# Half-row stage of a two-layer kernel: DVE, ACT and GpSimd order, and the home of the row turns

## The chip, the cores and the metric

The kernel runs on one core of a Trainium2 chip. Its engines work side by side and meet by semaphores: TensorE (PE, its weight loads are listed as PEld), VectorE (DVE), ScalarE (ACT), GpSimd (POOL) and SyncE (SP), which issues most of the DMAs. The metric is the time of one execution on the device in microseconds (us), as the median of several runs.

## What the kernel computes

Two layers on x of shape (2, 512, 512), all in fp32 accuracy. The change lies in layer 0, which adds attention and a gated feed-forward part of the same normed input:

```python
xn = layernorm(x)
# attention: 32 query heads of 16, 8 key/value heads, rotary positions
scores = einsum('bhsd,bhtd->bhst', rope(q), repeat(rope(k), 4)) / sqrt(16)
scores = where(causal, scores, -inf)
out = einsum('bhst,bhtd->bhsd', softmax(scores), repeat(v, 4)) @ w_o
# feed-forward, hidden width 1792, each weight scaled by a rank-4 product
lin(x, w, su, sv) = einsum('bsh,oh->bso', x, w * (su @ sv))
ffn = lin(silu(lin(xn, gate_w, ...)) * lin(xn, up_w, ...), down_w, ...)
x = x + attention + ffn
```

Layer 1 (a second attention with sigmoid weights, and a second gated feed-forward part with low-rank additions) follows and is not touched.

## The kernel before

An fp32 product is made of three passes with operands split into a high and a low part (`three_pass`, L52 to L54): high x high, low x high, high x low.

The stage at hand (`attention_stage`) runs the gate and up products of the feed-forward part and the attention scores together. It has 224 steps, 16 for each of the 14 chunks of 128 hidden columns. In steps 4 to 211 TensorE works on half rows: a matmul that uses rows 0 to 63 and one that uses rows 64 to 127 run at the same time. In a step there are three such pairs of products (`pe_half`, L884), and at its end usually one pair of score matmuls.

The attention part goes over 16 head groups (2 batches x 8 key/value heads) with a period of 12 steps. For a group, "maxima" are scores with query rows on partitions (ten pieces, L1224); DVE adds the mask and takes the row maxima into `rmax` (L1161, and a small read of the accumulator). A period later the same scores come again with keys on partitions (ten "key pieces", L1250) with the row's minus maximum as one more stack row, so ACT can take the exponential at once (L1116). One more period later the value matmuls follow (L1264, 32 small ones on full rows).

Between maxima and key pieces stands the row turn. DVE writes the negated maxima into `negm` (`negate`, L1173), TensorE transposes them in two halves into a PSUM bank (`minus_max_low`, L1232, and `minus_max_high`, L1237), ACT copies the row out (L1099) and a DMA puts it into the query stack (L1105). Odd rows are turned in relative step 8 of the period, even rows in relative step 1 of the next.

PSUM has eight banks. Three hold the gate and up products. Three form the ring `wide`: maxima pieces, row turns and factor products (`su @ sv` of the next weights, L833) take its banks in order. Two form the ring `narrow`: key pieces and values. A unit may use a bank when the user three (or two) places before it is done, and TensorE waits for that (`Ring.free`).

For each chunk DVE multiplies factor product and raw weights into `w_eff` (`dve_combine`, L843), in two halves; ACT makes the high part (`act_hi`, L213) and GpSimd the low part (`pool_lo`, L217). For each product DVE makes the gated value (L284, behind a tanh of ACT, L277) and the hidden value (L290). Four pieces of the factors of later chunks and five of the next stage's are split into high and low here too (ACT; DVE at L774 and L141).

Each engine runs its own list in order. The lists are written by loops over the steps; a table (`PIECE_AT`, `LR0_LO_AT` and the like) says in which step a piece of work is placed, and the order of the `if`s its place within the step.

Of the kernel before, what the change touches and what calls it, by code (L numbers as in the profile page):

```python
# [15 lines left out]
ALU = mybir.AluOpType  # L16
# [879 lines left out]
ODD_ROWS_END, EVEN_ROWS_FROM = 8, 6  # L896
# [60 lines left out]
LR0_HI_AT, LR0_LO_AT = {9: 0, 22: 1, 38: 2, 54: 3}, {12: 0, 24: 1, 41: 2, 55: 3}  # L957
LRD0_PARTS = [slice(CH0 * P, CH0 * P + D)] + [slice(448 * n, 448 * (n + 1)) for n in range(4)]
LRD0_HI_AT, LRD0_LO_AT = {106: 0, 112: 1, 122: 2, 156: 3, 161: 4}, {108: 0, 115: 1, 124: 2, 158: 3, 163: 4}
# [5 lines left out]
def attention_stage(nc, e, d):  # L965
    with ExitStack() as ctx:
# [9 lines left out]
        rmax = sb("row_max", [P, 2, REP, 2])  # L976
        negm = sb("minus_max", [P, 2, 72])
# [6 lines left out]
        neg_done, neg_mm, neg_copied = sem("minus_max_ready"), sem("minus_max_mm_low_high"), sem("minus_max_copied")  # L984
# [13 lines left out]
        wide = Ring(e.bank[3:6], [(e.rope_products, 16), (up.eff[0], 1), (up.eff[1], 1)])  # L998
# [72 lines left out]
        def gpsimd(pool):  # L1071
# [20 lines left out]
        def scalar(act):  # L1092
            def minus_max_row(g, half):

                r, slot = rows_of(g)
                act.wait_ge(neg_mm, 4 * g + 2 * half + 2)
# [29 lines left out]
            for step in range(STEPS):  # L1126
# [10 lines left out]
                for k in range(2):  # L1137
                    if factor_at(step - 2 - 2 * k) and factor_at(step - 2 - 2 * k)[1] == k:
                        up.act_hi(act, *factor_at(step - 2 - 2 * k))
# [11 lines left out]
        def vector(dve):  # L1151
            def maxima(g, p):
                dve.wait_ge(s1_mm, PIECES * g + p + 1)
                if p == 0 and g >= 1:
                    dve.wait_ge(neg_done, 2 * g)
                at = 0
                for i, h in MAX_PIECES[p]:
# [5 lines left out]
                                             accum_out=rmax[:, 1 - i % 2, h, i // 2:i // 2 + 1]).then_inc(reduced, 1)  # L1163

            def negate(g, half):

                dve.wait_ge(reduced, NJ * REP * g + (NJ * REP if half else ODD_ROWS_END))
# [1152 lines left out]
```

## Time and profile before

| | us |
|---|---|
| median of 3 runs | 650.91 (650.9 to 651.13) |
| the profiled execution | 651.92 |
| its span in the trace | 650.2 |
| TensorE busy | 631.7 (97%) |
| DVE busy | 420.5 (65%) |
| ACT busy | 295.5 (45%) |
| GpSimd busy | 244.1 (38%) |

The half-row stage lies between about 51 and 312 us of the span. In the chain of work that ended last TensorE has 88% and DVE 7%. A busy share of TensorE is not a share of its peak: starts of matmuls are measured, their ends are modelled, and neighbours overlap. So a gap is best read as the distance between two starts.

### The profile page before, as it was taken

The page shows a single profiled execution, that of the slowest core. Times are in us where ns is not written, and L with a number is a line of the kernel's source. Part 1 is how long each engine was busy: PE and PEld are TensorE (multiplying, and loading weights), DVE is VectorE, ACT ScalarE, POOL GpSimd, SP SyncE. Part 2 cuts the span into 40 slices and gives each one's busy share as a digit, 9 for nine tenths or more (in the row PEclk, how much of TensorE's full clock was granted, in tenths as well). Part 3 has the DMA queues.
Part 4 walks back from the last instruction along what each step waited for, and adds up shares of the span by engine and source line. Part 5 has one row for each costly group of instructions (what it writes and reads, how often), then busy time and mean ns, then how long its engine had stood idle before and what let it go on. Part 6 is the DMA issues. An engine that isn't in the chain of part 4 may idle for free.

```text
span 650.2 us, 11301 instructions
## 1 busy us (share of the span) xinstructions
PE 631.7 (97%) x4136; PEld 511.5 (79%) x4136; DVE 420.5 (65%) x990; ACT 295.5 (45%) x558; POOL 244.1 (38%) x243
## 2 busy tenths in 40 slices
PE   8998999999999999998999999999999999999998
PEld 7887776777767767776888888888888888888886
DVE  6957877767787777772478663486655655646502
ACT  4333465545565555554345154264434344443321
POOL 4697332233322333322244448312244323323442
PEclk9999999999999999999999999999999999999999
DMA  9358343343433333111446502301101011112011
GB/s 338 139 164 216 65 113 89 102 95 102 95 80 81 81 69 82 50 56 44 135 153 196 173 4 55 112 0 34 33 33 66 33 33 33 33 34 81 11 54 65
DMA packets 24478, 55.78 MB, mean 86 GB/s; under 512 B 4068, under 2 KB 5320, under 8 KB 23432
## 3 DMA queue, kind: packets, MB, share of 16 engines
q1 hardware_dynamic: 23624, 54.74, 28.7%
q8 instruction: 33, 0.54, 0.4%
q10 hardware_dynamic: 800, 0.33, 0.2%
q14 instruction: 21, 0.17, 0.1%
HBM read 43.39 MB, written 11.54 MB: 84 GB/s over the span
## 4 chain that ended last, share of the span: by engine, by line
PE 88%; DVE 7%; issue 3%; DMA 1%; ACT 0%; SPq 0%; POOL 0%; ACTq 0%; DVEq 0%
PE bank L52 18%; PE bank L54 18%; PE bank L53 18%; PE bank L884 18%; PE bank L1264 6%; PE bank L1224 4%; DVE bank L1161 3%; PE bank L1250 1%; DVE up_w_eff L843 1%; PE bank L108 1%; DVE row_max L1161 1%; PE bank L344 1%; DMA x<-in_x 1%; PE bank L180 1%; PE bank L1232 1%
## 5 line engine op out<-in xcount | busy, mean ns | idle before, releaser
L884 PE MATMUL bank<-x0T_lo,up_w_hi 64*128 64x512 f32 x416 | 158.1, 411 | 0.0
L1161 DVE CUSTOM_DVE_ANT_0 bank<-bank,mask 128x512 f32<-128x512 f32 (+3 forms) x256 | 122.0, 510 | 52.2 <-PE bank L1224 50.7
L884 PE MATMUL bank<-x0T_hi,up_w_hi 64*128 64x512 f32 x416 | 135.1, 406 | 3.9 <-DVE hidden L290 1.9
L884 PE MATMUL bank<-x0T_hi,up_w_lo 64*128 64x512 f32 x416 | 130.6, 394 | 0.0
L1116 ACT ACTIVATE probs<-bank 128x512 f32<-128x512 f32 x160 | 93.7, 599 | 54.5 <-PE bank L1250 54.0
L1078 POOL TENSOR_SCALAR_AFFINE_SELECT probs<-probs 128x512 f32<-128x512 f32 x64 | 41.8, 654 | 158.4 <-ACT probs L1116 158.3
L382 POOL TENSOR_TENSOR down_h_lo<-hidden,down_h_hi 128x512 fp32r<-128x512 f32 x49 | 63.9, 1307 | 85.4 <-ACT down_h_hi L377 85.4
L217 POOL TENSOR_TENSOR up_w_lo<-up_w_eff,up_w_hi 128x512 fp32r<-128x512 f32 x50 | 68.3, 1372 | 38.9 <-ACT up_w_hi L213 38.7
L884 PEld LDWEIGHTS bank<-x0T_hi,up_w_hi 64*128 64x128 f32 x416 | 71.5, 187 | 11.2 <-issue 6.0
L884 PEld LDWEIGHTS bank<-x0T_lo,up_w_hi 64*128 64x128 f32 x416 | 76.2, 188 | 3.9 <-issue 0.2
L52 PE MATMUL bank<-down_w_hi,down_h_hi 128*128 128x512 f32 (+1 forms) x202 | 78.6, 389 | 0.0
L53 PE MATMUL bank<-down_w_hi,down_h_lo 128*128 128x512 f32 (+1 forms) x202 | 78.3, 388 | 0.0
L884 PEld LDWEIGHTS bank<-x0T_hi,up_w_lo 64*128 64x128 f32 x416 | 71.9, 187 | 3.4
L377 ACT ACTIVATE down_h_hi<-hidden 128x512 fp32r<-128x512 f32 x50 | 31.6, 631 | 89.4 <-PE bank L54 89.4
L1224 PE MATMUL bank<-k_stack,q_stack 48*128 48x512 f32 (+3 forms) x256 | 65.8, 316 | 1.5 <-DVE up_w_eff L843 1.5
L1250 PE MATMUL bank<-q_stack,k_stack 49*128 49x512 f32 x160 | 65.3, 408 | 0.1
L284 DVE SCALAR_TENSOR_TENSOR up_gated<-up_tanh,bank 128x512 f32<-128x512 f32 x50 | 34.2, 684 | 36.7 <-ACT up_tanh L277 36.7
L1224 PEld LDWEIGHTS bank<-k_stack,q_stack 48*128 48x128 f32 x256 | 47.3, 186 | 10.4 <-issue 5.5
L290 DVE SCALAR_TENSOR_TENSOR hidden<-up_gated,bank 128x512 f32<-128x512 f32 x50 | 34.2, 685 | 23.9 <-PE bank L54 22.9
L1816 POOL TENSOR_SCALAR_AFFINE_SELECT weights_T<-weights_T 128x128 f32<-128x128 f32 x32 | 9.9, 311 | 93.4 <-ACT weights_T L1808 93.4
L53 PEld LDWEIGHTS bank<-down_w_hi,down_h_lo 128*128 128x128 f32 x202 | 38.0, 188 | 7.8
L52 PEld LDWEIGHTS bank<-down_w_hi,down_h_hi 128*128 128x128 f32 x202 | 38.0, 188 | 7.8
(189 smaller groups left out, 1424.9 us busy)
## 6 DMA issues: line engine op xcount, KB each, us to landing
w_raw<-in_w_gate_up SPq DMA_DIRECT2D x25, 512.0 KB, 4.2
w_raw<-in_w_down SPq DMA_DIRECT2D x25, 256.0 KB, 3.0
q_stack<-q_hi SPq DMA_DIRECT2D x32, 128.0 KB, 3.3
att<-att_T SPq DMA_DIRECT2D x16, 256.0 KB, 2.2
lr_raw<-in_lr SPq DMA_DIRECT2D x1, 2048.0 KB, 12.4
q_hi<-rope_hi SPq DMA_DIRECT2D x8, 256.0 KB
q_lo<-rope_lo SPq DMA_DIRECT2D x8, 256.0 KB
q_stack<-q_lo SPq DMA_DIRECT2D x16, 128.0 KB, 3.6
```

Of the source, the lines that this page charges most:

```text
L52: pe.matmul(out, w_hi, m_hi, start=first, stop=False, skip_group_check=True)
L53: pe.matmul(out, w_lo, m_hi, start=False, stop=False, skip_group_check=True)
L54: return pe.matmul(out, w_hi, m_lo, start=False, stop=last, skip_group_check=True)
L217: pool.tensor_tensor(self.half(self.w_lo[:, o % 2], k), self.half(self.w_eff, k), f32(self.half(self.w_hi[:, o % 2], k)), ALU.subtract).th ...
L382: pool.tensor_tensor(self.h_lo[:, k % 2, :], self.hid[:, o, b * S:(b + 1) * S], f32(self.h_hi[:, k % 2, :]), ALU.subtract).then_inc(self.h ...
L884: mm = pe.matmul(self.product_bank(o, b, k)[:, :], w[rows, o % 2, c, k, :], x[b][rows, c, :], start=begins and at == 0, stop=not begins an ...
L1078: pool.affine_select(out=diag, in_=diag, compare_op=ALU.is_ge, fill=0.0, base=0, pattern=[[0, REP], [1, P]], channel_multiplier=-1).then_i ...
L1116: act.activation(pt[:, block_of(g, j, i), :, :], narrow.bank(("keys", g, p))[:, :].rearrange("p (h s) -> p h s", h=REP), ACT.Exp).then_inc ...
L1161: dve.tensor_tensor_reduce(out=own, in0=own, in1=e.mask[:, S - w:S], scale=1.0, scalar=NEG, op0=ALU.add, op1=ALU.max, accum_out=rmax[:, 1 ...
L1224: mm = pe.matmul(max_ring(g, p).bank(("maxima", g, p))[:, at:at + w], qst[K, slot, h, i * P:(i + 1) * P], kst[K, slot, 0:w], start=(n == 0 ...
L1250: pe.matmul(narrow.bank(("keys", g, p))[:, :], kst[K, slot, j * P:(j + 1) * P], qst[K, slot, :, i * P:(i + 1) * P], start=True, stop=True) ...
L1264: last = pe.matmul(bank[32 * h:32 * (h + 1), j * P:], e.v[:, b, j, kv, :], pt[:, own, h, :], start=(j == 0), stop=(j == NJ - 1), skip_grou ...
```

## The change

- The sign: DVE's `negate` and its tile go. TensorE turns the maxima themselves (`rmax`, now 72 columns wide), and ACT's copy of the row has `scale=-1.0`. DVE's first and seventh maxima piece of a group wait until the former group's turn has read `rmax`.
- The bank: the row turns take their bank from `narrow` (with key pieces and values) and no longer from `wide`. `wide` starts with another of its three banks.
- DVE: the combine of a chunk's first half comes in the step of its factor product (one step earlier), both combines ahead of the hidden products; the hidden product of the second batch comes one step later; low parts of factors come behind the hidden products, and most of them in other steps.
- ACT and GpSimd: the high and low parts of the last chunk's second half come two steps earlier on ACT and three on GpSimd, the low part of its first half one step earlier. One tanh at the start comes two steps earlier, one factor copy four steps earlier.

The core of the diff:

```diff
-GATE_TANH_AT = {(0, 1): 14, (CH0 - 2, 1): 208}
+GATE_TANH_AT = {(0, 1): 12, (CH0 - 2, 1): 208}
+LAST_FACTORS_AT = 16 * (CH0 - 2) + 1
+HI_AFTER, LO_AFTER, LAST_HI_AFTER, LAST_LO_AFTER = (2, 4), (3, 5), (2, 2), (2, 2)
...
-LR0_HI_AT, LR0_LO_AT = {9: 0, 22: 1, 38: 2, 54: 3}, {12: 0, 24: 1, 41: 2, 55: 3}
+LR0_HI_AT, LR0_LO_AT = {9: 0, 22: 1, 38: 2, 50: 3}, {12: 0, 30: 1, 42: 2, 54: 3}
...
-        wide = Ring(e.bank[3:6], [(e.rope_products, 16), (up.eff[0], 1), (up.eff[1], 1)])
+        wide = Ring([e.bank[4], e.bank[5], e.bank[3]], [(up.eff[0], 1), (up.eff[1], 1), (e.rope_products, 16)])
...
-                wide.place(("minus_max", g, half), neg_copied, 2 * g + half + 1)
+                narrow.place(("minus_max", g, half), neg_copied, 2 * g + half + 1)
...
-                    if factor_at(step - 3 - 2 * k) and factor_at(step - 3 - 2 * k)[1] == k:
-                        up.pool_lo(pool, *factor_at(step - 3 - 2 * k))
+                    own = factor_at(step - (LAST_LO_AFTER if step >= LAST_FACTORS_AT else LO_AFTER)[k])
+                    if own and own[1] == k:
+                        up.pool_lo(pool, *own)
...
-                act.activation(negrow[:, half, :], wide.bank(("minus_max", g, half))[0:2 * REP, 0:P],
-                               ACT.Copy).then_inc(neg_copied, 1)
+                act.activation(negrow[:, half, :], narrow.bank(("minus_max", g, half))[0:2 * REP, 0:P],
+                               ACT.Copy, scale=-1.0).then_inc(neg_copied, 1)
...
                 if p == 0 and g >= 1:
-                    dve.wait_ge(neg_done, 2 * g)
+                    dve.wait_ge(row_mm, 4 * g - 2)
+                if p == ODD_PIECES and g >= 1:
+                    dve.wait_ge(row_mm, 4 * g)
...
-                dve.tensor_scalar(negm[:, half, 0:2 * REP], rmax[:, half].rearrange("p h x -> p (h x)"), -1.0, None,
-                                  ALU.mult).then_inc(neg_done, 1)
...
-                if step in LR0_LO_AT:
-                    part = LR0_LO_AT[step]
-                    dve.wait_ge(e.lr0_lo, part + 2)
-                    factor_low(dve, e, LR0_REST[part], 1, part + 2)
...
                 for o, b in halves(step - 1):
                     up.dve_gate(dve, o, b)
+                if factor_at(step - 1) and not in_products(step - 1):
+                    up.dve_combine(dve, *factor_at(step - 1))
+                if factor_at(step) and in_products(step):
+                    up.dve_combine(dve, *factor_at(step))
                 for o in range(CH0):
                     for b in range(B):
-                        if step == UP_HIDDEN_AT.get((o, b), 16 * o + 8 * b + 8):
+                        if step == UP_HIDDEN_AT.get((o, b), 16 * o + 9 * b + 8):
                             up.dve_hidden(dve, o, b)
-                if factor_at(step - 1):
-                    up.dve_combine(dve, *factor_at(step - 1))
+                if step in LR0_LO_AT:
+                    part = LR0_LO_AT[step]
+                    dve.wait_ge(e.lr0_lo, part + 2)
+                    factor_low(dve, e, LR0_REST[part], 1, part + 2)
...
             def minus_max_low(g, half):
-                pe.wait_ge(neg_done, 2 * g + half + 1)
-                wide.free(pe, ("minus_max", g, half))
-                pe.transpose(wide.bank(("minus_max", g, half))[0:72, 0:64], negm[0:64, half, :],
-                             e.ident[0:64, 0:64]).then_inc(neg_mm, 1)
+                pe.wait_ge(reduced, NJ * REP * g + (NJ * REP if half else ODD_ROWS_END))
+                narrow.free(pe, ("minus_max", g, half))
+                pe.transpose(narrow.bank(("minus_max", g, half))[0:72, 0:64], rmax[0:64, half, :],
+                             e.ident[0:64, 0:64]).then_inc(row_mm, 1)
```

DVE at the start of the stage, before: the end of the fifth maxima piece of group 0 (bank4), a low part of the factors (`lr0`), a hidden product, the sixth piece (bank6), the sign change.

```order
L1161 ISA bank4,row_max<-bank4,mask 128x256
L1161 ISA row_max 128x1
L774 SCALAR_TENSOR_TENSOR lr0<-lr0,factor_signs,lr0_raw 128x768
L290 SCALAR_TENSOR_TENSOR hidden0<-up0_gated,bank1 128x512
L1161 ISA bank6,row_max<-bank6,mask 128x256
L1161 ISA row_max 128x1
L1161 ISA bank6,row_max<-bank6,mask 128x256
L1161 ISA row_max 128x1
L1172 MEMSET minus_max 128x2x64
L1173 TENSOR_SCALAR minus_max<-row_max 128x8
```

The same place now:

```order
L1169 ISA bank5,row_max<-bank5,mask 128x256
L1169 ISA row_max 128x1
L290 SCALAR_TENSOR_TENSOR hidden0<-up0_gated,bank1 128x512
L774 SCALAR_TENSOR_TENSOR lr0<-lr0,factor_signs,lr0_raw 128x768
L1169 ISA bank6,row_max<-bank6,mask 128x256
L1169 ISA row_max 128x1
L1169 ISA bank6,row_max<-bank6,mask 128x256
L1169 ISA row_max 128x1
L284 SCALAR_TENSOR_TENSOR up0_gated<-up0_tanh,bank2 128x512
```

Hidden and low part have changed places, the sign change is gone, and a gated value has come up from behind the eighth piece.

DVE from the ninth maxima piece of group 4 (steps 64 to 67), before: hidden, ninth piece (bank3), tenth piece (bank5), sign change, the two combines, the first piece of group 5 (bank4).

```order
L290 SCALAR_TENSOR_TENSOR hidden0<-up0_gated,bank0 128x512
L1161 ISA bank3,row_max<-bank3,mask 128x384
...
L1161 ISA bank3,row_max<-bank3,mask 128x128
...
L1161 ISA bank5,row_max<-bank5,mask 128x384
...
L1161 ISA bank5,row_max<-bank5,mask 128x128
...
L1173 TENSOR_SCALAR minus_max<-row_max 128x8
L843 SCALAR_TENSOR_TENSOR up0_w_eff<-bank4,w_raw 128x512
L843 SCALAR_TENSOR_TENSOR up0_w_eff<-bank3,w_raw 128x512
L1161 ISA bank4,row_max<-bank4,mask 128x512
```

The same place now:

```order
L1169 ISA bank4,row_max<-bank4,mask 128x384
...
L1169 ISA bank4,row_max<-bank4,mask 128x128
...
L843 SCALAR_TENSOR_TENSOR up0_w_eff<-bank5,w_raw 128x512
L290 SCALAR_TENSOR_TENSOR hidden0<-up0_gated,bank0 128x512
L1169 ISA bank3,row_max<-bank3,mask 128x384
...
L1169 ISA bank3,row_max<-bank3,mask 128x128
...
L843 SCALAR_TENSOR_TENSOR up0_w_eff<-bank4,w_raw 128x512
L1169 ISA bank5,row_max<-bank5,mask 128x512
```

The first combine and the hidden product stand between the ninth and the tenth piece.

TensorE at the odd row turn of group 7 (step 99), before: the second factor product (bank3), the first half of the turn (bank4), products, the second half.

```order
L833 MATMUL bank3<-lr0 128x256 [waits maxima]
L833 MATMUL bank3<-lr0 128x256
L1232 MATMUL bank4<-ident,minus_max 72x64 [waits up0_low_half_eff,minus_max_ready]
L884 MATMUL bank0<-x0T_hi,up0_w_hi 128x512
L884 MATMUL bank1<-x0T_lo,up0_w_hi 128x512
L884 MATMUL bank0<-x0T_hi,up0_w_lo 128x512
L884 MATMUL bank2<-x0T_hi,up0_w_hi 128x512 [waits up0_hidden_ready,up0_w_lo_ready]
L1237 MATMUL bank4<-ident,minus_max 72x64 [waits minus_max_mm_low_high]
```

And now:

```order
L833 MATMUL bank5<-lr0 128x256 [waits maxima]
L833 MATMUL bank5<-lr0 128x256
L1228 MATMUL bank6<-ident,row_max 72x64 [waits exp_done,maxima]
L884 MATMUL bank0<-x0T_hi,up0_w_hi 128x512
L884 MATMUL bank1<-x0T_lo,up0_w_hi 128x512
L884 MATMUL bank0<-x0T_hi,up0_w_lo 128x512
L884 MATMUL bank2<-x0T_hi,up0_w_hi 128x512 [waits up0_hidden_ready,up0_w_lo_ready]
L1233 MATMUL bank6<-ident,row_max 72x64 [waits row_max_mm_low_high]
```

TensorE's sequence is the same; the turn's bank is one of the two key banks, and it waits for maxima and an exponential in place of the sign change and a combine.

## Rows read from the trace of the kernel before

**Rows 1.** The page's busy times: us, share of the span, instructions.

```profile
PE 631.7 (97%) x4136; PEld 511.5 (79%) x4136; DVE 420.5 (65%) x990; ACT 295.5 (45%) x558; POOL 244.1 (38%) x243
```

**Rows 2.** TensorE's waits, 50 to 312 us: total, times, longest.

```profile
PE bank L1232 <- DVE minus_max L1173: 4.6, 5, 1.4
...
PE bank L1232 <- DVE up_w_eff L843: 1.6, 4, 0.4
PE bank L1224 <- DVE up_w_eff L843: 1.5, 3, 0.5
```

**Rows 3.** Chain of waits: start, us, what; four of sixteen value blocks.

```profile
84.31 2.29 PE bank L1264 x32
...
129.59 2.29 PE bank L1264 x32
...
143.44 2.36 PE bank L1264 x32
...
295.67 2.29 PE bank L1264 x32
```

**Rows 4.** Timeline at the start: start, us, engine, line, operation [idle before].

```profile
59.32 1.01 DVE L774 SCALAR_TENSOR_TENSOR lr<-lr,factor_signs,lr_raw 128x768 fp32r<-128x768 f32 x1
60.25 0.68 DVE L290 SCALAR_TENSOR_TENSOR hidden<-up_gated,bank 128x512 f32<-128x512 f32 x1
...
61.07 0.47 PE L884 MATMUL bank<-x0T_hi,up_w_hi 64*128 64x512 f32 x1 [1.85 <-DVE hidden L290]
...
59.41 3.15 POOL L557 TENSOR_TENSOR down_h_lo<-rope_sum,down_h_hi 64x1024 fp32r<-64x1024 f32 x1
```

**Rows 5.** Windows: us, busy by engine, then granted clock, DMA share, GB/s.

```profile
62.00:66.00 4.00, 3.96 (x26) 3.28 (x22) 2.86 (x15) 0.27 (x1) 0.56 (x1) 0.57 0.02 6
84.00:300.00 216.00, 206.69 (x1973) 155.32 (x1972) 161.84 (x548) 121.47 (x236) 64.77 (x79) 1.00 0.33 84
```

**Rows 6.** Timeline ahead of the odd turn of group 1, DVE and GpSimd.

```profile
74.93 1.62 DVE L774 SCALAR_TENSOR_TENSOR lr<-lr,factor_signs,lr_raw 128x768 fp32r<-128x768 f32 x1
...
74.45 1.29 POOL L217 TENSOR_TENSOR up_w_lo<-up_w_eff,up_w_hi 128x512 fp32r<-128x512 f32 x1 [1.78 <-ACT up_w_hi L213]
```

**Rows 7.** The sign change: its line's durations in ns; one of them; GpSimd beside it.

```profile
L1173 DVE TENSOR_SCALAR minus_max<-row_max x32: 107/172/1226, 62.7 to 292.6; 128x8 f32<-128x8 f32 x32
...
171.87 1.20 DVE L1173 TENSOR_SCALAR minus_max<-row_max 128x8 f32<-128x8 f32 x1
...
170.40 2.65 POOL L217 TENSOR_TENSOR up_w_lo<-up_w_eff,up_w_hi 128x512 fp32r<-128x512 f32 x2
```

**Rows 8.** Timeline at the first score of group 5, TensorE, then DVE.

```profile
124.82 0.22 PE L1224 MATMUL bank<-k_stack,q_stack 48*128 48x128 f32 x1
...
127.09 0.58 PE L884 MATMUL bank<-x0T_hi,up_w_lo 64*128 64x512 f32 x2
127.32 0.39 PE L884 MATMUL bank<-x0T_lo,up_w_hi 64*128 64x512 f32 x1
128.19 0.47 PE L1224 MATMUL bank<-k_stack,q_stack 48*128 48x512 f32 x1 [0.48 <-DVE up_w_eff L843]
...
125.58 0.56 DVE L1161 CUSTOM_DVE_ANT_0 bank<-bank,mask 128x384 f32<-128x384 f32 x1
...
126.31 0.60 DVE L1161 CUSTOM_DVE_ANT_0 bank<-bank,mask 128x384 f32<-128x384 f32 x1
...
127.36 1.29 DVE L843 SCALAR_TENSOR_TENSOR up_w_eff<-bank,w_raw 128x512 f32<-128x512 f32 x2
```

**Rows 9.** Timeline at key piece seven of group 3: ACT, then weight loads.

```profile
123.01 0.60 ACT L1116 ACTIVATE probs<-bank 128x512 f32<-128x512 f32 x1 [0.99 <-PE bank L1250]
...
123.55 0.18 PEld L1250 LDWEIGHTS bank<-q_stack,k_stack 49*128 49x128 f32 x1
```

**Rows 10.** Timeline at the last factors: GpSimd, then TensorE.

```profile
291.20 2.65 POOL L217 TENSOR_TENSOR up_w_lo<-up_w_eff,up_w_hi 128x512 fp32r<-128x512 f32 x2
...
293.90 0.49 PE L884 MATMUL bank<-x0T_hi,up_w_hi 64*128 64x512 f32 x1 [1.64 <-POOL up_w_lo L217]
```

More of the change, by code:

```diff
@@ L895 @@
 PIECES = len(KEY_PIECES)
-ODD_ROWS_END, EVEN_ROWS_FROM = 8, 6
+ODD_ROWS_END, ODD_PIECES, EVEN_ROWS_FROM = 8, 6, 6
 PIECE_AT, FIRST_MAX_AT = [0, 1, 2, 3, 4, 5, 7, 8, 9, 10], list(range(10))
@@ L1095, in minus_max_row @@
                 r, slot = rows_of(g)
-                act.wait_ge(neg_mm, 4 * g + 2 * half + 2)
+                act.wait_ge(row_mm, 4 * g + 2 * half + 2)
                 if g >= 1:
                     act.wait_ge(neg_row[half], 16 * g)
-                act.activation(negrow[:, half, :], wide.bank(("minus_max", g, half))[0:2 * REP, 0:P],
-                               ACT.Copy).then_inc(neg_copied, 1)
+                act.activation(negrow[:, half, :], narrow.bank(("minus_max", g, half))[0:2 * REP, 0:P],
+                               ACT.Copy, scale=-1.0).then_inc(neg_copied, 1)
                 act.wait_ge(neg_copied, 2 * g + half + 1)
@@ L1137, in scalar @@
                 for k in range(2):
-                    if factor_at(step - 2 - 2 * k) and factor_at(step - 2 - 2 * k)[1] == k:
-                        up.act_hi(act, *factor_at(step - 2 - 2 * k))
+                    own = factor_at(step - (LAST_HI_AFTER if step >= LAST_FACTORS_AT else HI_AFTER)[k])
+                    if own and own[1] == k:
+                        up.act_hi(act, *own)
                 for o, b in halves(step):
@@ L1154, in maxima @@
                 if p == 0 and g >= 1:
-                    dve.wait_ge(neg_done, 2 * g)
+                    dve.wait_ge(row_mm, 4 * g - 2)
+                if p == ODD_PIECES and g >= 1:
+                    dve.wait_ge(row_mm, 4 * g)
+                if p == g == 0:
+                    dve.wait_ge(e.v_out, B)
+                    dve.memset(rmax[:, :, 2 * REP:], 0.0)
                 at = 0
@@ L1162, in maxima @@
                                              in1=e.mask[:, S - w:S], scale=1.0, scalar=NEG, op0=ALU.add, op1=ALU.max,
-                                             accum_out=rmax[:, 1 - i % 2, h, i // 2:i // 2 + 1]).then_inc(reduced, 1)
-            def negate(g, half):
-                dve.wait_ge(reduced, NJ * REP * g + (NJ * REP if half else ODD_ROWS_END))
-                if g >= 1:
-                    dve.wait_ge(neg_mm, 4 * g - 2 + 2 * half)
-                elif half == 0:
-                    dve.wait_ge(e.v_out, B)
-                    dve.memset(negm[:, :, 2 * REP:], 0.0)
-                dve.tensor_scalar(negm[:, half, 0:2 * REP], rmax[:, half].rearrange("p h x -> p (h x)"), -1.0, None,
-                                  ALU.mult).then_inc(neg_done, 1)
+                                             accum_out=rmax[:, 1 - i % 2, 2 * h + i // 2:2 * h + i // 2 + 1]).then_inc(reduced, 1)
             dve.wait_ge(e.mask_in, 16)
@@ L1229, in minus_max_low @@
             def minus_max_low(g, half):
-                pe.wait_ge(neg_done, 2 * g + half + 1)
-                wide.free(pe, ("minus_max", g, half))
-                pe.transpose(wide.bank(("minus_max", g, half))[0:72, 0:64], negm[0:64, half, :],
-                             e.ident[0:64, 0:64]).then_inc(neg_mm, 1)
+                pe.wait_ge(reduced, NJ * REP * g + (NJ * REP if half else ODD_ROWS_END))
+                narrow.free(pe, ("minus_max", g, half))
+                pe.transpose(narrow.bank(("minus_max", g, half))[0:72, 0:64], rmax[0:64, half, :],
+                             e.ident[0:64, 0:64]).then_inc(row_mm, 1)
             def minus_max_high(g, half):
-                pe.wait_ge(neg_mm, 4 * g + 2 * half + 1)
-                pe.transpose(wide.bank(("minus_max", g, half))[0:72, 64:P], negm[64:P, half, :],
-                             e.ident[64:P, 64:P]).then_inc(neg_mm, 1)
+                pe.wait_ge(row_mm, 4 * g + 2 * half + 1)
+                pe.transpose(narrow.bank(("minus_max", g, half))[0:72, 64:P], rmax[64:P, half, :],
+                             e.ident[64:P, 64:P]).then_inc(row_mm, 1)
             def key_scores(g, p):
```

12 lines of the change are left out of this document (4 added, 8 removed).

## The prediction

> **What bounds the kernel now.** Read first the engines' busy time: TensorE is busy for 631.7 of 650.2 us [rows 1], so only time in which TensorE stands still can be won. Then its waits inside the half-row stage [rows 2]: for DVE's sign change of the row maxima (five times, 1.4 us the longest), and for `up_w_eff`, DVE's combine, ahead of a row turn or a score. The list adds up to less than what is lost, since a matmul's modelled end covers part of each gap: a score starts at 128.19, 0.87 after the product at 127.32, where 0.23 is usual (127.09 to 127.32), so 0.64 is lost, and 0.48 is listed [rows 8].
>
> So I count by distances. The value matmuls of a head group stand in the chain of waits as one block of 32. There are sixteen blocks, one per twelve steps. From the block at 84.31 to that at 295.67 there are fourteen distances, 211.36 us together; the shortest is 143.44 - 129.59 = 13.85 [rows 3]. Eleven of the fourteen periods hold two factor products, which cost one more slot of 0.23; the shortest holds none. The floor is 14 x 13.85 + 11 x 0.23 = 196.4, and 15.0 us stand above it. Ahead of 84.31 stand two more losses: the start of the stage (61.07) and the odd row turn of group 1.
>
> **The change part by part.** TensorE keeps its instructions and their order; banks and waits change. The profiled run took 651.92, 1.0 more than the median of the plain runs; the sum is made against the former.
>
> *Start.* TensorE stands for 1.85 us until 61.07, released by the hidden product that DVE began at 60.25, behind a low part of the factors that took 1.01 [rows 4]. Then the granted clock reads 0.57 from 62 to 66, against 1.00 later [rows 5]: a loss of 4 x 0.43 = 1.7. With hidden ahead of the low part it runs from 59.32 to 60.00, and TensorE goes on near 60.07, 1.0 earlier. The cover that is lost concerns GpSimd: its rope low part, queued at 59.41, waited for DVE's low part until 60.33 and then took 2.2 (to 62.56) [rows 4]. It will now go first, to about 61.7. What such company costs DVE is seen in the next low part of the factors: 1.62 instead of 1.01, beside GpSimd's low part that began at 74.45 [rows 6]. So DVE's low part runs from 61.7 to 62.7, and the sixth maxima piece of group 0 behind it is reduced near 63.5. The odd row turn, which needs that piece, could go at 60.07 + 2 x 0.94 + 0.23 = 62.2: a new wait of 1.3. Piece ten of the group is then scored near 65.6, where it was at 67.07 before; gain 1.5. Bounds: 3.0 if DVE is not held, and -0.2 if two shorter stops (1.0 and 1.3) bring the low clock back. I take 1.5, since stops of 1.4 [rows 2] and 1.64 [rows 10] elsewhere left the clock at 1.00 [rows 5].
>
> The Trainium skill bears on this place. "SBUF — State Buffer", section "Who interferes with whom", says that a DVE instruction with two SBUF inputs and a GpSimd instruction that reads SBUF exclude each other, and that whichever starts first keeps the port to its end. By that rule the new order is dear at the start; without it the forecast would be 1.5 lower. The trace agrees (1.62 against 1.01).
>
> *Odd turn of group 1.* The 1.62 us low part [rows 6] also delays that group's sixth piece and sign change; this is the wait of 1.4 [rows 2]. The low part moves six steps on, behind piece ten, to a step without maxima, where only the value block follows. Gain 1.4.
>
> *Sign change.* 32 DVE instructions go: 0.17 us at the median, up to 1.23. The long ones lie beside GpSimd: 1.20 from 171.87, while GpSimd's two low parts ran from 170.40 to 173.05 [rows 7]. On ACT the sign is a scale in a copy that is there anyway. The trace has no such copy with a sign; I bound its cost by zero and by the DVE instruction it replaces, 0.17, and take zero: the copy is waited for half a step later.
>
> *Turn bank and combines.* Today four odd turns wait for the bank of a factor product until its combine, and three first scores do [rows 2, 8]. With the turns out of the three wide banks and the first combine a step earlier, neither waits for it. But the hidden product of the second batch moves one step on, behind that combine. Where the factor falls into the step of the last piece, that costs. DVE can take piece nine near 125.2 (its scores end at 125.04), 0.73 for it (125.58 to 126.31), then combine and hidden at 0.60 each (two combines take 1.29 with the tail), so piece ten starts at 127.15, not 126.31, and is reduced 0.9 later, 128.05. The even turn could go at 127.32 + 2 x 0.23 = 127.78 [rows 8]: a wait of 0.27 in place of 0.64. In the two other places of the factor I find DVE in time, in one of them by 0.1 only.
>
> *Key banks.* The odd turn now stands between key pieces six and seven, so piece seven needs the exponential of six instead of that of five. At group 3 that exponential ends at 123.61 and the weights of piece seven load at 123.55 [rows 9]: 0.06 is lacking. With about 0.1 for the semaphore and for a weight load that is no longer hidden I take 0.15, in the seven groups whose step is as short as here (no factor, no other wait in it), 1.0. Bounds: nothing, or a whole exponential, 0.60 [rows 9], at each of 31 turns, 18.6.
>
> *Last factors.* GpSimd makes both low parts from 291.20 to 293.85, and TensorE stands 1.64 until 293.90 [rows 10]. With the high parts two steps behind the factors and the first low part ahead of a mask, only the second starts at 291.2 and ends at 292.5; TensorE could go at 292.1. Of 1.8 (by starts) 0.45 stays.
>
> *Sum.* Of the 15.0 there stay 3 x 0.27 = 0.8, key pieces 1.0, last factor 0.45, and 0.75 for small ones (even turns 0.4, an exponential behind a factor copy 0.35): 3.0. Gain 12.0 + 1.5 + 1.4 = 14.9, less 0.4 for waits not found: 14.5. 651.92 - 14.5 = 637.4, and 1.0 less for the plain median: 636.4.
>
> **Rivals.**
> *DVE falls behind.* Combine and hidden, 1.2 us, now stand ahead of maxima in the eleven periods with factors. If each loses 0.6 at the turn that follows, 6.6 of the gain goes: 643.0. For it: 0.1 of slack in one place. Against it: behind every value block DVE stands idle and catches up, and 32 sign changes are gone.
> *Slower: the key banks become the chain.* Thirteen users instead of eleven share two banks, and each turn holds one until ACT, in order, has copied it. From 14.5 / 31 = 0.47 per turn nothing is won; at 0.60 the time is 636.4 + 18.6 = 655.0. For it: group 3 lacks 0.06 already. Against it: ACT is busy 45% of the time [rows 1], and the value block (2.3 us, [rows 3]) covers the even turn.
> *Handed back behind the stage.* The next stage finds its weights late: 650.4. Against it: TensorE's 97% [rows 1] leaves little waiting anywhere.
> *The start comes out whole.* DVE is not held, the clock stays up and the small waits (1.5) do not come: 636.4 - 1.5 - 1.5 = 633.4. Against it: the 1.62 of [rows 6].
>
> **How the numbers follow.** Forecast 0.69 (alone 632.5 to 640), DVE late 0.14, start whole 0.10, key banks 0.04, handed back 0.03. The range is 631.5 to 644: at the low end all of 15.0, 3.0 and 1.4 would give 631.5; DVE late with the low clock back (1.7 more) gives 644.7, just beyond the high one. About 0.2% (1.3 us) is what a measurement can tell. Faster takes the first three cases and a little of the others, 0.94; within 0.2% the handed-back case, 0.02; slower 0.04.
>
> **What would show it.** Right: no wait of TensorE on a combine ahead of a turn or a score; value blocks 13.8 to 14.4 apart; turns behind the late factor waiting 0.2 to 0.4 on maxima; the first low part over 2 us long beside GpSimd and the clock at 1.00 behind it; key piece seven waiting 0.1 to 0.2 on an exponential; one wait on the last low part below 0.6. Wrong: turns that wait half a microsecond on maxima in most periods, keys that wait on the row copy, the granted clock low again at the start, or a new wait behind the stage.

## The result and the profile after

The changed kernel takes 639.82 us (median of 4 runs, 639.04 to 640.22) against 650.97; the ratio is 0.9827, 95% interval 0.981 to 0.9844. Forecast were 636.4, within 631.5 to 644.0. Of the 14.5 us expected, 11.2 came; in the profiled executions 11.8 (651.92 to 640.16; span 650.2 to 638.4). Of the 36 runs of the kernel before that were made beside the experiments, 18 have a mean granted clock of 1.00 and take 650.5 us on the mean, and 18 one of 0.997 and take 652.0; the profiled one is of the second kind (0.997), and all runs of the changed kernel read 1.00.

The page's busy times, to be held against [rows 1]:

```profile
PE 626.0 (98%) x4136; PEld 512.0 (80%) x4136; DVE 409.3 (64%) x958; ACT 294.4 (46%) x558; POOL 242.5 (38%) x243
```

TensorE's waits from 50 to 312 us (what waits and for what: us in total, times, longest), where [rows 2] stood:

```profile
PE bank L884 <- DVE hidden L290: 1.3, 2, 0.9
PE bank L1228 <- DVE row_max L1169: 0.9, 1, 0.9
PE bank L884 <- DVE up_gated L284: 0.8, 2, 0.5
PE bank L52 <- DVE up_gated L284: 0.4, 1, 0.4
PE bank L884 <- POOL up_w_lo L217: 0.2, 1, 0.2
```

No turn (L1228) and no score waits for a combine any more, and the last low part costs 0.2 here where it cost 1.6. Of the two waits for a hidden product one is the start's, 0.93 where it was 1.85, and the other is new. Two products wait for a gated value, where one did before (0.4). The chain of waits at four of the sixteen value blocks (start, us, what), as in [rows 3]:

```profile
81.46 2.36 PE bank L1260 x32
...
124.39 2.36 PE bank L1260 x32
...
138.17 2.36 PE bank L1260 x32
...
282.76 2.36 PE bank L1260 x32
```

The first is 2.8 earlier than before (0.4 of it because the whole stage begins earlier, at 50.31 and not 50.68). From the first block to the fifteenth it is 201.30, where it was 211.36: 10.06 won. These two gains, less 1.0 lost behind the stage (below), make the 11.8. The period without factor products lasts 13.78 (124.39 to 138.17).

The start, in the timeline (start, us, engine, line, operation, idle before and its releaser); [rows 4] has the same place before:

```profile
58.94 0.68 DVE L290 SCALAR_TENSOR_TENSOR hidden<-up_gated,bank 128x512 f32<-128x512 f32 x1
59.54 2.67 DVE L774 SCALAR_TENSOR_TENSOR lr<-lr,factor_signs,lr_raw 128x768 fp32r<-128x768 f32 x1
...
59.03 2.37 POOL L557 TENSOR_TENSOR down_h_lo<-rope_sum,down_h_hi 64x1024 fp32r<-64x1024 f32 x1
...
59.77 0.47 PE L884 MATMUL bank<-x0T_hi,up_w_hi 64*128 64x512 f32 x1 [0.93 <-DVE hidden L290]
...
63.15 0.22 PE L1228 MATMUL bank<-ident,row_max 64*72 64x64 f32 x1 [0.95 <-DVE row_max L1169]
...
67.90 0.47 PE L884 MATMUL bank<-x0T_hi,up_w_hi 64*128 64x512 f32 x1 [0.35 <-DVE hidden L290]
```

The hidden product runs first, and the stop ahead of it is 0.93, where it was 1.85. The low part behind it takes 2.67 beside GpSimd's, and the odd turn pays 0.95 for that, where 1.3 was forecast. The wait at 67.90 (0.51 by the distance of starts, 0.74 less 0.23) was not forecast: a hidden product stands behind a combine there. The clock stays up (windows: length, busy by engine, granted clock, DMA share, GB/s), where [rows 5] read 0.57:

```profile
59.00:67.00 8.00, 6.28 (x57) 5.59 (x58) 8.00 (x26) 0.75 (x2) 2.40 (x2) 1.00 0.29 109
```

### The profile page after: what moved, and what is told of

The parts are those of the page before. It is cut to its first block, busy times and chain, and to the rows that moved or that the text cites. A ratio compares the mean times of both kernels' runs of the same rounds, so it can differ in the third digit from the quotient of the medians.

```text
span 638.4 us, 11254 instructions
## 1 busy us (share of the span) xinstructions
PE 626.0 (98%) x4136; PEld 512.0 (80%) x4136; DVE 409.3 (64%) x958; ACT 294.4 (46%) x558; POOL 242.5 (38%) x243
## 4 chain that ended last, share of the span: by engine, by line
PE 88%; DMA 4%; DVE 3%; ACT 2%; issue 1%; SPq 1%; POOL 1%; ACTq 0%; DVEq 0%
PE bank L884 21%; PE bank L52 18%; PE bank L54 18%; PE bank L53 17%; PE bank L1260 6%; PE bank L1220 3%; PE bank L1246 2%; DMA w_raw<-in_w_o 2%; PE bank L108 1%; PE bank L180 1%; DMA x<-in_x 1%; DMA hidden<-in_lrd 1%; PE bank L344 1%; DVE bank L1169 1%; DMA q_stack<-minus_max_rows 1%
## 5 line engine op out<-in xcount | busy, mean ns | idle before, releaser
L884 PE MATMUL bank<-x0T_lo,up_w_hi 64*128 64x512 f32 x416 | 156.1, 407 | 0.0
L884 PE MATMUL bank<-x0T_hi,up_w_hi 64*128 64x512 f32 x416 | 139.1, 400 | 2.7 <-DVE hidden L290 1.3
L884 PE MATMUL bank<-x0T_hi,up_w_lo 64*128 64x512 f32 x416 | 136.5, 395 | 0.0
L884 PEld LDWEIGHTS bank<-x0T_hi,up_w_hi 64*128 64x128 f32 x416 | 73.2, 186 | 11.2 <-issue 5.3
L884 PEld LDWEIGHTS bank<-x0T_lo,up_w_hi 64*128 64x128 f32 x416 | 74.7, 186 | 3.2
L884 PEld LDWEIGHTS bank<-x0T_hi,up_w_lo 64*128 64x128 f32 x416 | 73.5, 185 | 3.8
```

What stands on the lines that cost most here:

```text
L884: mm = pe.matmul(self.product_bank(o, b, k)[:, :], w[rows, o % 2, c, k, :], x[b][rows, c, :], start=begins and at == 0, stop=not begins an ...
```

## The experiments

Times are medians of 4 to 7 runs. These medians also hold a stop behind the stage that comes and goes (its own part below), so each verdict rests on distances in the trace as well. "Head" is from the first half-row product to the first value block; "14" is the sum of the fourteen distances between value blocks; the next four columns are mean distances by where the factor products fall in the period: none (3 periods), third and fourth step (4), seventh and eighth (3), eleventh and twelfth (3); the fourteenth, with the last factors, is in none of the four. "Behind" is what the later stop took. Ratios are to the kernel before, in runs beside it. The heads of before and e10 hold a stretch at a lower granted clock (0.57 and 0.63 from 62 to 66 us), the others do not.

| kernel | median | ratio | head | 14 | none | 3rd | 7th | 11th | behind |
|---|---|---|---|---|---|---|---|---|---|
| before | 650.97 | 1 | 33.55 | 211.36 | 14.16 | 15.26 | 15.31 | 15.18 | 0 |
| changed | 639.82 | 0.9827 | 31.15 | 201.30 | 13.80 | 14.41 | 14.23 | 14.94 | 1.0 |
| e1 sign alone | 642.42 | 0.9862 | 32.06 | 202.57 | 13.79 | 14.73 | 14.17 | 14.57 | 0.2 |
| e10 sign, load kept | 646.46 | 0.9927 | 33.95 | | 13.80 | 15.17 | 14.45 | 15.08 | 0 |
| e2 turns wide | 637.26 | 0.9781 | 30.88 | 199.12 | 13.60 | 14.09 | 14.33 | 14.79 | 0.4 |
| e9 even turns wide | 636.93 | 0.978 | 30.98 | 199.12 | 13.61 | 14.11 | 14.08 | 15.00 | 0 |
| e3 combines late | 641.94 | 0.9857 | 30.58 | 204.14 | 13.80 | 14.75 | 14.02 | 15.67 | 0.5 |
| e5 hidden first | 637.60 | 0.9781 | 30.57 | 200.40 | 13.79 | 14.41 | 14.06 | 14.86 | 0 |
| e11 wide, orders | 634.86 | 0.975 | 29.40 | 198.46 | 13.60 | 14.09 | 14.36 | 14.44 | 0 |
| e12 even wide, orders | 634.23 | 0.9745 | 29.49 | 197.22 | 13.62 | 14.10 | 13.88 | 14.60 | 1.1 |

**e1, the sign alone**, on the kernel before (DVE's two waits for a turn that has read `rmax` come with it, as in the change):

```diff
-                dve.tensor_scalar(negm[:, half, 0:2 * REP], rmax[:, half].rearrange("p h x -> p (h x)"), -1.0, None, ...)
-                pe.wait_ge(neg_done, 2 * g + half + 1)
+                pe.wait_ge(reduced, NJ * REP * g + (NJ * REP if half else ODD_ROWS_END))
-                               ACT.Copy).then_inc(neg_copied, 1)
+                               ACT.Copy, scale=-1.0).then_inc(neg_copied, 1)
```

> The kernel before with one part of the change: the sign goes to the scale of ACT's copy and DVE's 32 sign changes are gone; banks, combines and low parts stay where they were. By the steps of the prediction the two even turns that waited 1.1 each for a sign change of 1.2 beside GpSimd start at once and three other turns gain 0.17 each: 2.2 to 2.8 faster, about 648.4; every wait on a combine is still there. Rival: a lighter DVE is what the whole change is about, then most of its 11 us come from here: 640 to 643.

Measured: 642.42, ratio 0.9862 (0.9839 to 0.9884). That is 1.4% or 9 us, nearly four times what the theory gave it, and what the rival said. A part of the waits that it took away was in the trace of before, but not in [rows 2], which hold TensorE's matmuls only. The same view for its weight loads, of the kernel before, then of e1:

```profile
PEld bank L1232 <- DVE minus_max L1173: 10.2, 20, 1.7
```

```profile
PEld bank L1224 <- DVE row_max L1165: 2.2, 3, 1.3
```

Twenty turns waited for a sign change with their weight load. Five of them are those of [rows 2], whose loads show 6.4 of the 10.2 us; the other fifteen waited 0.17 to 0.35 each, 3.8 us together, and show no wait at the matmul. Even the shortest period of before, which I took for the floor, holds such a wait (timeline of before; DVE, then TensorE):

```profile
142.04 0.14 DVE L1161 DVE_READ_ACCUMULATOR2_ANT row_max<- 128x1 f32 x1
142.22 0.17 DVE L1173 TENSOR_SCALAR minus_max<-row_max 128x8 f32<-128x8 f32 x1
...
142.44 0.25 PE L1232 MATMUL bank<-ident,minus_max 64*72 64x64 f32 x1
```

The last maximum is there at 142.18, the sign change ends at 142.39, the turn starts at 142.44. From value matmul to value matmul this period lasts 13.57 in e1, where it was 13.92 (13.85 by the chain). And waits on a combine went that no sign change stood in: with bank and order as before, no turn is listed with one (1.6 in [rows 2]), and of the first scores' 1.5 this is left in e1:

```profile
PE bank L1216 <- DVE up_w_eff L843: 0.4, 2, 0.2
```

**e10, DVE's load without the wait.** Is it the link in the chain that cost, or DVE's time? This is e1, but DVE makes the 32 sign changes all the same, into a tile that nobody reads:

```diff
+                    if MAX_END[p] in (ODD_ROWS_END, NJ * REP):
+                        half = 0 if MAX_END[p] == ODD_ROWS_END else 1
+                        dve.tensor_scalar(negm[:, half, 0:2 * REP], rmax[:, half, 0:2 * REP], -1.0, None, ALU.mult)
```

> The kernel before with the sign on ACT's copy, but DVE still makes its 32 sign changes at the same places, into a tile that nobody reads: DVE's load of before without the wait. Theory (what cost was the link in the chain: last maximum, semaphore, sign change, semaphore, weight load of the turn): the gain stays, 642 to 644, and no turn waits on a sign change. Rival (DVE's time is what cost, 10.7 us of it): the gain is gone, 649 to 652.

Measured: 646.46, ratio 0.9927 (0.991 to 0.9943): between the two, so both are true in part. Over the first thirteen distances (its profile shows a lower clock behind them) before has 195.00, e10 190.67 and e1 186.53: 4.3 for the link and 4.1 for the load. The load costs nothing in the periods without factors (13.80 against 13.79) and 0.3 to 0.5 in each with them. There the waits of turns and first scores on a combine are back, as large as in [rows 2], and more products wait for a gated value than in e1 (1.1, 2 there). Lines of e10: DVE's instruction with count, busy us and mean ns; TensorE's waits:

```profile
L1199 DVE TENSOR_SCALAR minus_max<-row_max 128x8 f32<-128x8 f32 x32 | 10.8, 337 | 1.1
```

```profile
PE bank L884 <- DVE up_gated L284: 1.9, 7, 0.7
...
PE bank L1229 <- DVE up_w_eff L843: 1.6, 4, 0.4
PE bank L1221 <- DVE up_w_eff L843: 1.5, 3, 0.5
```

So DVE, 65% busy, was late in the periods with factors before the change. ACT pays nothing for the sign: its 32 copies take 267 ns at the median before and 266 after.

**e2, turns back in the ring of three; e9, the even turns alone.** The changed kernel with the line below (e9 for the even turns only; in e2 the ring also starts with the same bank as before):

```diff
-                narrow.place(("minus_max", g, half), neg_copied, 2 * g + half + 1)
+                wide.place(("minus_max", g, half), neg_copied, 2 * g + half + 1)
```

> The changed kernel with the row turns back in the ring of three banks, all else as changed. Theory: once the first combine stands a step earlier the bank is free when the odd turn wants it, so the turns' home is worth little: 0 to 0.7 slower than 639.8, no odd turn waits on a combine, and the three waits of key piece six (0.2 each) go. Rival: the home is what removed the waits on combines; then four odd turns (0.4 each) and three first scores (0.66 each) wait again, 3.6 slower, 643.4.

> The changed kernel with the even row turns alone back in the ring of three banks; the odd ones stay with the key pieces. Theory: what the new home costs is paid by the value block: with the even turn directly ahead of it in a ring of two, it needs the exponential of the first key piece (start of its weight load 138.13, end of that exponential 137.91), 0.2 in each period, and nothing at the odd turn. Then periods without factors last 13.6 again instead of 13.8 and the kernel takes 637.3 to 637.9. Rival, as predicted: the odd turn ahead of key piece seven is what costs; then nothing changes here, 639.5, periods 13.8.

Measured: 637.26 and 636.93. Both are faster than the changed kernel, so the new home of the turns, taken whole, costs 2.2 in the fourteen distances, which neither expectation of e2 had. It does not cost at key piece seven, where I had put it: no load of that piece waits in the changed kernel. The value block pays (changed kernel at 138, then e9 at 137: ACT's exponential of key piece one, the last product, the value block's weight load):

```profile
137.31 0.60 ACT L1118 ACTIVATE probs<-bank 128x512 f32<-128x512 f32 x1 [1.09 <-PE bank L1246]
...
137.67 0.39 PE L884 MATMUL bank<-x0T_hi,up_w_lo 64*128 64x512 f32 x1
...
138.13 0.19 PEld L1260 LDWEIGHTS bank<-probs,v_ones 128*32 128x32 f32 x8 [0.41 <-ACT probs L1118]
```

```profile
136.58 0.60 ACT L1121 ACTIVATE probs<-bank 128x512 f32<-128x512 f32 x1 [1.10 <-PE bank L1249]
...
136.91 0.39 PE L884 MATMUL bank<-x0T_hi,up_w_lo 64*128 64x512 f32 x1
...
137.25 0.16 PEld L1263 LDWEIGHTS bank<-probs,v_ones 128*32 128x32 f32 x8 [0.25 <-ACT probs L1121]
```

In a ring of two, a unit needs the bank of the user two places before it. With the even turn directly ahead of the value block that user is key piece one; without, it is the last key piece of the period before. In the changed kernel all fourteen blocks start 0.25 to 0.26 behind the end of that exponential, the mark of a wait; in e9 0.07 to 0.19 behind it. Counted from the last product that is 0.50 on the mean against 0.35, and 14 x 0.15 = 2.1. The waits of the value blocks' weight loads say the same, 2.0 less in e9 (changed kernel, then e9):

```profile
PEld bank L1260 <- ACT probs L1118: 6.0, 15, 0.5
```

```profile
PEld bank L1263 <- ACT probs L1121: 4.0, 15, 0.4
```

The odd turn costs nothing there, and gains: with it in the ring of three the periods with factors in the seventh step last 14.33, without it 14.08.

**e3, the combines as before** (both a step behind their factor product and behind the hidden products):

```diff
-                if factor_at(step) and in_products(step):
-                    up.dve_combine(dve, *factor_at(step))
...
-                        if step == UP_HIDDEN_AT.get((o, b), 16 * o + 9 * b + 8):
+                        if step == UP_HIDDEN_AT.get((o, b), 16 * o + 8 * b + 8):
                             up.dve_hidden(dve, o, b)
+                if factor_at(step - 1):
+                    up.dve_combine(dve, *factor_at(step - 1))
```

> The changed kernel with DVE's order of combines and hidden products as before (both combines a step behind their factor product and behind the hidden products, the second batch's hidden product a step earlier). Theory: three first scores (0.66 each) and four second factor products (0.38 each) wait for a combine again, 3.5, and the four products that now wait for a hidden product behind the combine (0.51, 0.22, 0.29, 0.29) do not, 1.3: net 2.2 slower, 642.0. Rival: with the turns out of the three banks the order of the combines no longer matters; then only the 1.3 shows: 638.5.

Measured: 641.94, 2.1 slower, as the theory said; 2.84 longer in the distances, 0.57 shorter in the head. The waits are the ones named:

```profile
PE bank L1218 <- DVE up_w_eff L843: 2.3, 3, 1.0
...
PE bank L833 <- DVE up_w_eff L843: 0.9, 4, 0.2
```

**e4, the last factors split late**:

```diff
-HI_AFTER, LO_AFTER, LAST_HI_AFTER, LAST_LO_AFTER = (2, 4), (3, 5), (2, 2), (2, 2)
+HI_AFTER, LO_AFTER, LAST_HI_AFTER, LAST_LO_AFTER = (2, 4), (3, 5), (2, 4), (3, 5)
```

> The changed kernel with the last chunk's second half split as late as before (high part four and low part five steps behind its factor product, not two). Theory: TensorE waits 1.8 for GpSimd's last low part, where it waits 0.4 now: 1.4 slower, 641.2. Rival: something else ends late there now and covers it: no change, 639.8.

Measured: 640.99; the fourteenth distance grows from 14.73 to 16.09, by 1.36. As expected.

**e5, hidden products ahead of combines** in the same step:

> The changed kernel with the hidden products ahead of the combines in the same step. Theory: the products that wait for a hidden product behind a combine (0.51 at the start, 0.22, 0.29 and 0.29 in the three periods with the late factor) start at once: 1.3 faster, 638.5. Rival: the combine, 0.6 later, is then late for the second factor product and the first scores: the 1.3 is given back or more, 639.8 to 641.5.

Measured: 637.60. The head gives 0.58, the periods with factors in the seventh step 0.17 each; 1.0 of the median may be the stop behind the stage, which this profile lacks, and up to 0.5 a wait for the transfer of a row at 209.41 that only the changed kernel's profile has. The three late periods give next to nothing: the wait moves. First the changed kernel (hidden product, then the product that wants it, whose second half starts at 122.53, 0.45 behind the first), then e5 (the last read of a maximum, a key score, the even turn):

```profile
121.71 0.68 DVE L290 SCALAR_TENSOR_TENSOR hidden<-up_gated,bank 128x512 f32<-128x512 f32 x1
...
122.08 0.92 PE L884 MATMUL bank<-x0T_hi,up_w_hi 64*128 64x512 f32 x2
```

```profile
122.41 0.14 DVE L1169 DVE_READ_ACCUMULATOR2_ANT row_max<- 128x1 f32 x1
...
122.17 0.39 PE L1246 MATMUL bank<-q_stack,k_stack 49*128 49x512 f32 x1
122.60 0.25 PE L1228 MATMUL bank<-ident,row_max 64*72 64x64 f32 x1
```

With combine and hidden ahead of piece ten, DVE is 0.2 to 0.3 late in that step whichever goes first; either the product pays (0.22, 0.29, 0.29) or the turn (0.20, 0.28, 0.29).

**e6, the first low part of the factors one step later** (`LR0_LO_AT` 13 for 12):

> The changed kernel with the first low part of the factors one step later, behind the sixth maxima piece of group 0. Theory (DVE is held by GpSimd's rope low part, which runs from 59.0 to 61.4): the low part ends at 62.4 as it does now or a little later, the sixth piece is reduced at about 60.5, the odd turn no longer waits: 0.9 faster, 638.9; the low part itself again takes over 1.5. Rival: the pieces behind it are as late as before and hold the scores by their banks: no change, 639.8.

Measured: 638.46; the head is 0.90 shorter, as expected. But the low part did not take over 1.5 (GpSimd, DVE, the odd turn):

```profile
58.92 2.38 POOL L557 TENSOR_TENSOR down_h_lo<-rope_sum,down_h_hi 64x1024 fp32r<-64x1024 f32 x1
...
61.54 1.01 DVE L774 SCALAR_TENSOR_TENSOR lr<-lr,factor_signs,lr_raw 128x768 fp32r<-128x768 f32 x1
...
61.83 0.21 PE L1228 MATMUL bank<-ident,row_max 64*72 64x64 f32 x1
```

It begins when GpSimd's instruction has just ended (61.30) and takes 1.01. In the changed kernel the same instruction took 2.67: it began 0.5 into GpSimd's and ended 0.8 after it. The Trainium skill ("SBUF — State Buffer", section "Who interferes with whom") states that a DVE instruction with two SBUF inputs contends with a GpSimd instruction that reads SBUF, that the port they share is an exclusive lock, and that the order of issue decides which of them blocks. The trace agrees here, with 2.67 beside GpSimd's instruction and 1.01 behind it. A step's delay avoids the company and the turn's wait, and gives back 0.9 us.

**e7, the next stage's low parts (L141) behind the gated values** of their step:

> The changed kernel with the low parts of the next stage's factors behind the gated values of their step instead of ahead. Theory: the two products that wait for a gated value behind such a low part (0.65 at 176.2, 0.50 at 234.0) start at once: 1.15 faster, 638.7. Rival: the low part then delays a maxima piece and a turn by as much: no change.

Measured: 638.14; the two periods are shorter by 0.6 each (15.52 to 14.93, 14.96 to 14.36). The chain in the changed kernel, DVE and then TensorE:

```profile
174.66 0.68 DVE L141 TENSOR_TENSOR lrd<-hidden,lrd 32x512 fp32r<-32x512 f32 x1
175.38 0.69 DVE L284 SCALAR_TENSOR_TENSOR up_gated<-up_tanh,bank 128x512 f32<-128x512 f32 x1
...
176.21 0.47 PE L884 MATMUL bank<-x0T_hi,up_w_hi 64*128 64x512 f32 x1 [0.49 <-DVE up_gated L284]
```

**e8, the second low part of the factors back at step 24**:

> The changed kernel with the second low part of the factors back six steps earlier, ahead of the odd row turn of group 1. Theory: that turn waits 1.2 to 1.4 again, 641.1. Rival: the wait was one of the sign change, which is gone: 0 to 0.3 slower, 640.0.

Measured: 640.24, 0.4 slower by medians and 0.76 in the head: between the two. The turn of group 1 waits again, but 0.36 by the list, where it was 1.42 with the sign change behind the low part (before) and 0.96 with the sign on ACT (e1); the cost is half of what I gave this edit.

**e11 and e12, what the runs suggest together.** e11 has all turns in the ring of three, the orders of e5 (but combines first where the factors fall into the third and fourth step), e6 and e7; e12 the same with the odd turns in the ring of two.

> The changed kernel with the turns in the ring of three banks, hidden products ahead of the combines except where the factor products fall into the second and third step of a period, the first low part of the factors a step later, and the next stage's low parts behind the gated values. If the gains of the single runs add up (2.2 for the banks, 0.9 for the low part, 1.2 for the gated values, 0.6 at the start and 0.6 in three periods for the order): 639.8 - 5.5 = 634.3. Rival: they are the same waits seen twice, or DVE is late elsewhere once TensorE runs on: 636 to 637.

> The kernel of the last run but with the odd row turns with the key pieces (only the even ones in the ring of three banks). Theory: four odd turns waited there for the bank of a factor product (0.43 each by the distance of starts, at 102.67, 158.93, 215.86 and 272.12), and with the odd turns out of that ring they don't: 634.9 - 1.7 = 633.1. Rival: key piece seven or the scores that follow take up the wait: 634.9.

Measured: 634.86, ratio 0.975 (0.9732 to 0.9768), and 634.23, ratio 0.9745 (0.9731 to 0.9759). The single gains nearly add up in e11 (634.3 expected). The wait that e12 was to remove is this one of e11:

```profile
PE bank L1235 <- DVE up_w_eff L843: 1.2, 4, 0.3
```

It is gone: the periods with factors in the seventh step fall from 14.36 to 13.88. The medians of the two differ by 0.6 only, and their runs overlap; 0.3 came back in one period of e12's profile, and the stop behind the stage was in it. Both beat the changed kernel, by 0.8 and 0.9%.

**The stop behind the stage.** In the profile of the changed kernel TensorE loses 1.0 us at 345.22, long after the edited stage; before does not have it. Changed (ACT, GpSimd, TensorE), then before:

```profile
341.47 1.25 ACT L1453 ACTIVATE wo_hi<-w_raw 128x512 fp32r<-128x512 f32 x2 [1.78 <-DMA w_raw<-in_w_o]
...
343.32 1.85 POOL L382 TENSOR_TENSOR down_h_lo<-hidden,down_h_hi 128x512 fp32r<-128x512 f32 x1 [2.78 <-ACT down_h_hi L377]
...
345.22 0.50 PE L52 MATMUL bank<-down_w_hi,down_h_hi 128*128 128x512 f32 x1 [0.66 <-POOL down_h_lo L382]
```

```profile
353.34 0.63 ACT L1457 ACTIVATE wo_hi<-w_raw 128x512 fp32r<-128x512 f32 x1 [0.83 <-DMA w_raw<-in_w_o]
...
355.32 1.30 POOL L382 TENSOR_TENSOR down_h_lo<-hidden,down_h_hi 128x512 fp32r<-128x512 f32 x1 [1.96 <-ACT down_h_hi L377]
```

The output weights are asked for at the same place (330.05 and 342.88, each 1.4 behind the start of the first matmul on `reciprocal_stack`) and land 11.4 later, not 10.4. ACT waits for them ahead of the high part of the hidden values, and GpSimd's low part follows. In the fourteen profiles this landing takes 10.4 to 11.6 and the stop 0 to 1.3, and neither follows an edit: e5, e9, e10 and e11 have no stop (landings of 10.5 to 10.7), e4, e8 and e12 over 1 (11.5 and 11.6). So the transfer seems to vary by itself; as each kernel has one profile, that is not shown, nor whether the kernel before meets the stop less often.

## Why the prediction was right, and where it was not

- *What bounds the kernel.* Right: TensorE's stops in this stage were what could be won, and counting by distances found more than the list. Wrong: I read the waits for its matmuls alone. Under the weight loads the sign change stood with fifteen turns more, 3.8 us.
- *The sign change.* The step that failed most. It was priced as five waits and otherwise at nothing; alone it gives 9 us where the whole change gives 11 (e1), half by the shorter chain from maximum to turn, half by DVE's time (e10). Over the first thirteen distances e1 (186.53) and the changed kernel (186.57) are even: what the earlier combines give there, the new bank and the delayed gated values take back (2.9 by e3; 2.0 by e2 and 1.2 by e7). Beyond the sign the change gains 1.3 at the last factors (16.04 to 14.73) and 0.9 in the head.
- *The sum.* It survived, since a count by distances takes in causes that one has not found. In that there is luck: the waits that the prediction names make about 8.5 of the 15.0 (four sign changes 3.2, four turns 1.6, three scores 1.9, the last factor 1.8), and that this change would take away the other 6.5 as well was assumed, not argued. The last step, 1.0 less for the plain median, most likely counts the low clock at the start twice: half of before's runs do not have it, and the start's gain, made against the profiled run, holds it already. Without that step the forecast is 637.4.
- *The floor.* 13.85 was no floor, for it held a sign change's wait; the shortest periods seen since are 13.6 without factors and 13.88 with them (e12), so the 0.23 for the factors was near. By these the floor is 3 x 13.6 + 11 x 13.88 = 193.5, and 17.9 stood above it, not 15.0. The change won 10.06 of these, where 12.0 were forecast.
- *Turn bank and combines.* The combines: right (2.1 by e3). But the bank was not what removed their waits: with the turns back in the old ring no turn waits for a combine either (e2). And with the sign gone most of these waits go without new bank and order (e1), and come back with DVE's load (e10): they show that DVE was late.
- *Key banks.* Right that the smaller ring costs, and nearly in size (1.0 forecast, 2.2 measured, far below the 18.6 of the bound); wrong in place, so the size is luck: the unit that pays is the value block, in every period, not key piece seven in seven. The 0.15 a time was a guess with no row for its 0.1; 0.15 came, in fourteen places and not in seven. I had looked behind the odd turn only, and not at what stands behind the even one.
- *The late factor.* 0.27 in three periods was forecast for the even turn; 0.22, 0.29 and 0.29 came, at a product that wants the hidden value (at the turn only with hidden products first, e5), and the same wait at the start (0.51) was not seen.
- *Start and odd turn of group 1.* 2.9 forecast, 2.4 measured in the head. The long low part (2.67) came as forecast, the new wait was 0.95 and not 1.3, and the clock read 1.00. But about 1.7 of the 2.4 (4 x 0.43, [rows 5]) is the low clock of the profiled run of before, and e1, with the old start, kept 1.00 too (last part). So against a run of before without it the new start and odd turn give some 0.7 by an estimate from these two numbers. The second low part is worth 0.8, not 1.4 (e8), as part of that wait was the sign change's.
- *Small waits.* Two low parts of the next stage (0.6 each) were counted as gone. They moved, and now delay gated values by as much (e7). The last factor: 0.45 forecast, 0.39 by the starts around 280.9.
- *Behind the stage.* 0.4 was forecast for waits not found; 1.0 came behind a transfer. "Handed back" as a rival had the weights late, but as an effect of the change, which the runs do not show.
- *The signs.* Seen were: no wait on a combine ahead of a turn or score, the long low part, the clock at 1.00 and the short wait on the last low part. Not seen were the waits of key piece seven and of 0.2 to 0.4 of the late turns. Ten of the fourteen distances lie within 13.8 to 14.4, four above (14.73 to 15.52). Of the signs of being wrong one came, a new wait behind the stage.

The rival "DVE falls behind" was wrong for the change, which lightens DVE, but it describes the kernel before, as e10 shows.

## What to carry to other kernels

A TensorE instruction may wait with its weight load: read the waits of both rows before a small instruction on another engine is priced, and count a turn that stands in both once. An instruction of 0.17 us costs its link in the chain and, where its engine is late, its place in the queue, and the second shows as waits on other instructions (4.3 and 4.1 us here in thirteen periods). Done by a scale in a copy of ACT that was there anyway, it cost nothing that these profiles show. When a unit moves into a ring of banks, ask of every unit behind it, not only of the one moved, which earlier user it now needs.

## What was not expected of the hardware

The same stop of TensorE at the last low part, 1.63 or 1.64 us, left the granted clock at 1.00 in before ([rows 10]) and in e1, and at 0.72 in the profile of e10 (windows behind the stop; e1, then e10):

```profile
283.60:289.00 5.40, 5.36 (x58) 3.43 (x60) 0.69 (x1) 1.94 (x4) 0.63 (x1) 1.00 0.02 4
```

```profile
290.00:296.00 6.00, 6.00 (x50) 3.48 (x52) 0.69 (x1) 1.28 (x3) 0.63 (x1) 0.72 0.01 3
```

The stop at the start does the same: behind 1.85 us the clock reads 0.57 from 62 to 66 in before ([rows 4], [rows 5]), and behind 1.86 it stays at 1.00 in e1 (the matmul that ends the stop, and the window):

```profile
61.13 0.47 PE L884 MATMUL bank<-x0T_hi,up_w_hi 64*128 64x512 f32 x1 [1.86 <-DVE hidden L290]
```

```profile
62.00:66.00 4.00, 3.27 (x32) 2.88 (x30) 3.15 (x14) 0.27 (x1) 0.62 (x1) 1.00 0.13 48
```

So the length of one stop does not tell whether the clock falls.

And GpSimd's low part of the hidden values takes 1.30 in before and 1.85 in the changed kernel, where it began at 343.32, while DVE was in a subtraction of two SBUF tiles (from 343.34 by the timeline): in that pair GpSimd was the longer one, though it began 0.02 earlier. In e1 the same pair began 0.03 apart in the same order, at 345.67, and there GpSimd took 1.30 and DVE 1.82 instead of 0.68. With starts this near the trace does not tell which of the two is held up.
